# Running sums of a graph layer: one chain of steps in PSUM, or two interleaved chains in SBUF

**Profiler page.** How to read it: one execution, slowest core, us unless ns; L and a number is a source line. 1 busy time by engine, 2 the same in 40 slices (tenths; PEclk the granted TensorE clock), 3 DMA queues, 4 the chain that set the end, 5 groups by cost and what they waited for, 6 DMA issues and landing times. The chain is left out here.

```text
span 10973.1 us, 53360 instructions
## 1 busy us (share of the span) xinstructions
PE 2695.9 (25%) x11750; PEld 2175.0 (20%) x11750; DVE 3743.0 (34%) x7364; ACT 1910.7 (17%) x3038; POOL 6280.8 (57%) x6228
## 2 busy tenths in 40 slices
PE   8341000000300000000300000001725556666564
PEld 6230000000300000000300000001624445555453
DVE  7565555332333333332433333332500111111025
ACT  0111111111411111111411111111101111111112
POOL 0467777765477777776477777775263443333421
PEclk9999999998655555555655555555757777777787
DMA  1445555554555555554555555554521111111127
GB/s 58 145 161 181 193 185 191 192 186 164 174 197 186 189 189 185 186 189 153 189 188 192 187 185 186 192 187 148 168 35 31 32 32 32 39 38 39 31 88 240
DMA packets 586920, 1580.55 MB, mean 144 GB/s; under 512 B 134856, under 2 KB 373780, under 8 KB 548020
## 3 DMA queue, kind: packets, MB, share of 16 engines
q1 hardware_dynamic: 306900, 896.47, 22.4%
q0 software_dynamic: 278608, 668.34, 21.0%
q10 hardware_dynamic: 1296, 14.68, 0.3%
HBM read 819.25 MB, written 759.77 MB: 144 GB/s over the span
## 5 line engine op out<-in xcount | busy, mean ns | idle before, releaser
L890 POOL DMA_INDIRECT acc<-feature_table,staged_indices x4608 | 4741.2, 1029 | 2289.6 <-issue 1871.1
L968 DVE SCALAR_TENSOR_TENSOR ps<-ps,keep_within_node,acc 128x256 f32<-128x256 f32 x4689 | 2309.6, 493 | 3765.1 <-DVE ps L968 1558.7
L1285 POOL DMA_INDIRECT acc<-attention_table,idx x1024 | 973.1, 950 | 1317.5 <-DVEq L1538 984.0
L845 ACT COPY acc<-ps 128x1024 f32<-128x1024 f32 (+1 forms) x787 | 796.6, 1012 | 3693.4 <-DVE ps L968 3228.6
L930 PE MATMUL ps<-work,carry_from_partition 128*128 128x256 f32 x4 | 2.4, 715 | 4397.0 <-ACT work L845 4397.0
L1358 PE MATMUL ps<-work 128*128 128x256 f32 x3136 | 818.1, 407 | 553.1 <-issue 485.6
L1500 DVE TENSOR_TENSOR acc<-ps,work 128x512 f32<-128x512 f32 x196 | 135.4, 691 | 2322.8 <-DMA feature_table<-acc 1295.4
L1368 PE MATMUL ps<-work,onehot 128*128 128x256 f32 x3136 | 782.3, 394 | 507.4 <-issue 506.9
L930 PEld LDWEIGHTS ps<-work,carry_from_partition 128*128 128x128 f32 x4 | 1.0, 313 | 4397.8 <-ACT work L845 4397.8
L1358 PEld LDWEIGHTS ps<-work 128*128 128x128 f32 x3136 | 640.0, 205 | 715.7 <-issue 560.1
L1368 PEld LDWEIGHTS ps<-work,onehot 128*128 128x128 f32 x3136 | 617.0, 197 | 644.6 <-issue 568.7
(11 more groups left out here) (325 smaller groups left out, 2614.5 us busy)
## 6 DMA issues: line engine op xcount, KB each, us to landing
unning_features_of_edges<-acc SPq DMA_DIRECT2D x195, 2048.0 KB
unning_features_of_edges<-work SPq DMA_DIRECT2D x96, 2048.0 KB
acc<-feature_table,staged_indices POOLq DMA_INDIRECT x4608
expert_rows<-acc SPq DMA_DIRECT2D x196, 256.0 KB
onehot<-feature_table SPq DMA_DIRECT2D x147, 256.0 KB
acc<-expert_rows SPq DMA_DIRECT2D x25, 1024.0 KB
feature_table<-acc SPq DMA_DIRECT2D x98, 256.0 KB
work<-expert_rows SPq DMA_DIRECT2D x24, 1024.0 KB, 7.6
```

What stands on the lines that cost most here:

```text
L845: nc.scalar.copy(sums_out[slot][:, 4 * j:4 * j + w].rearrange("p c f -> p (c f)"), ps[:, b:b + 2].rearrange("p a f -> p (a f)")[:, 0:w * D ...
L890: nc.gpsimd.indirect_dma_start(out=rows_in[r][:, k], out_offset=None, in_=table, in_offset=bass.IndirectOffsetOnAxis(ap=staged[:, r, k:k + ...
L968: nc.vector.scalar_tensor_tensor(state[k % HELD], state[(k - 1) % HELD if k else before], keep1[:, c + k:c + k + 1], rows_in[r][:, k], ALU ...
L1285: nc.gpsimd.indirect_dma_start(out=rows[:, i % 2, c], out_offset=None, in_=gat_table, in_offset=bass.IndirectOffsetOnAxis(ap=idx[1][:, i * ...
```

**Old kernel.**

| what | value |
|---|---|
| time, median of 3 runs | 10981.18 us (10974.2 to 10981.29) |
| profiled execution: its time, its span | 10974.9 us, 10973.1 us |
| POOL busy | 6280.8 us, 57% |
| DVE busy | 3743.0 us, 34% |
| ACT busy | 1910.7 us, 17% |
| PE busy | 2695.9 us, 25% |
| bytes read from and written to DRAM | 819.25 MB, 759.77 MB |

**Task.**

```python
def _gcn_layer(x, src, dst, norm, W, b, n_nodes):
    h = x @ W
    msg = h[src] * norm[:, None]
    out = jax.ops.segment_sum(msg, dst, num_segments=n_nodes)
    return out + b
...
x = x + _L0_gnn_ref(_layernorm(x, axis=-1), edge_index, batch0, ...)   # three such layers, GELU between
x = x + _L0_ffn_ref(_layernorm(x, axis=-1)[None], ...)[0]              # graph attention routing, four experts
```

**Patch.** Each partition's run is split into two halves of 782 columns, so there are 256 runs instead of 128. A chunk of 16 columns holds 8 of each half, and the steps alternate between the halves. A step reads its predecessor in the same half, two steps back, and waits for that one alone. DVE writes the running sum into the store buffer itself, and waits for the buffer's earlier store before a chunk. The copies by ACT and the PSUM rows are gone; ACT still stages the indices. There are two leading runs to repair for each partition. The preparation computes `keep`, carries and repair rows for the halves.

```diff
 LAPS = 24
-LAST = (16, 8, 3)
+LAST = (16, 8, 4)
...
-    C1 = -(-E1 // P)
+    H1 = -(-E1 // (2 * P))
+    C1 = 2 * H1
     E1P = P * C1
...
-        carry_from = sb("carry_from_partition", [P, P])
-        fix_at = sb("row_of_leading_run", [P, 1], I32)
+        carry_from = sb("carry_from_run_to_run", [P, 2, 2, P])
+        fix_at = sb("rows_of_leading_runs", [P, 2], I32)
...
-                    link(nc.vector.tensor_copy(prev, ps[:, 4, 0:1]))
-                    link(nc.vector.scalar_tensor_tensor(carry_from[:], ps[:, 3, 0:P], begin[:, 1:2], lower[:], ALU.is_equal, ALU.mult))
+                    nc.vector.tensor_copy(prev[:, 1:2], last[:, 0:1])
+                    link(nc.vector.tensor_copy(prev[:, 0:1], ps[:, 4, 0:1]))
+                    for of in range(2):
+                        for to in range(2):
+                            earlier = lower_or_same if (of, to) == (0, 1) else lower[:]
+                            nc.vector.scalar_tensor_tensor(carry_from[:, of, to], ps[:, 3, to * P:(to + 1) * P],
+                                                           last_node[:, of:of + 1], earlier, ALU.is_equal, ALU.mult)
...
-        state = [ps[:, k // 2, (k % 2) * D:(k % 2 + 1) * D] for k in range(U)]
         spare = onehot[:].rearrange("p a u m -> p (a u m)")
         selfs = spare[:, 0:4 * 2 * D].rearrange("p (r a f) -> p r a f", r=4, a=2)
-        fix, fixed = spare[:, 8 * D:9 * D], spare[:, 9 * D:10 * D]
-        sums_rows = sums_dram[0:E1P].rearrange("(p c) f -> p c f", p=P)
+        fix, fixed = spare[:, 8 * D:10 * D], spare[:, 10 * D:12 * D]
+        sums_rows = sums_dram[0:E1P].rearrange("(p h c) f -> p h c f", p=P, h=2)
+        W = U // 2
+        sources = idx[0][:].rearrange("p (h c) -> p h c", h=2)
+        keeps = keep1[:].rearrange("p (h c) -> p h c", h=2)
+        assert all(size % 4 == 0 for size in LAST)
 
...
                 second.begin()
             sums_out = outs[0:2] if l == 0 else outs
             S = len(sums_out)
-            HELD = 8 if l == 0 else U
-            FREE = HELD // 4
-            HELD_BY = 2 * FREE
...
-            s_stg, s_tick, s_c, s_free = (sem(c + n_) for c in (
-                "indices_staged", "pool_tick", "columns_summed", "four_copied"))
+            s_stg, s_tick, s_c = (sem(c + n_) for c in ("indices_staged", "pool_tick", "columns_summed"))
             s_carry, s_fixd = sem("carries" + n_), sem("fix_done" + n_)
             s_self = [sem(f"own_rows_in{r}" + n_) for r in range(4)]
             s_z, s_zp, s_zt, s_y, s_v, s_u, s_a, s_o = (sem(c + n_) for c in (
             s_xt = sem("x_tail_in" + n_)
 
             tails = [(4 * LAPS + j, j, LAPS, size, 4 * LAPS * U + sum(LAST[:j])) for j, size in enumerate(LAST)]
-            groups = lambda size: -(-size // 4)
-            copies = 4 * 4 * LAPS + sum(groups(size) for size in LAST)
             row_base = [l * 16 * (U * LAPS + sum(t[3] for t in tails if t[1] == r)) for r in range(4)]
             node_base = [l * 32 * len(range(r, PAIRS, 4)) for r in range(4)]
-            final = sums_out[tails[-1][0] % S][:, LAST[-1] - 1]
+            finals = [sums_out[tails[-1][0] % S][:, (h + 1) * LAST[-1] // 2 - 1] for h in range(2)]
             chunks_out = [16 * (1 + len(range(r, 4 * LAPS + len(LAST), S))) for r in range(S)]
 
             with nc.Block() as block:
                 @block.scalar
                 def _(act):
-                    act.sem_inc(s_free, FREE)
-
                     def put(m, r):
-                        nc.scalar.copy(staged[:, r], idx[0][:, bass.ds(m * U, U)]).then_inc(s_stg, 1)
-
-                    def copies_of(begun, slot, uses, size):
-                        for j in range(groups(size)):
-                            w = min(4, size - 4 * j)
-                            act.wait_ge(s_c, begun + (4 * U + 2 + 4 * j + w - (size == LAST[-1] and j == groups(size) - 1)))
-                            if j == 0:
-                                act.wait_ge(s_out[slot], uses * 16 + 16)
-                            b = 2 * (j % FREE)
-                            nc.scalar.copy(sums_out[slot][:, 4 * j:4 * j + w].rearrange("p c f -> p (c f)"),
-                                           ps[:, b:b + 2].rearrange("p a f -> p (a f)")[:, 0:w * D]).then_inc(s_free, 1)
+                        nc.scalar.copy(staged[:, r].rearrange("p (h c) -> p h c", h=2), sources[:, :, bass.ds(m * W, W)]).then_inc(s_stg, 1)
+
                     for m in range(4):
                         put(m, m)
                     with act.Fori(0, LAPS - 1) as g:
                         for r in range(4):
-                            copies_of(g * (4 * U) + r * U, r % S, g * (4 // S) + r // S, U)
+                            act.wait_ge(s_c, g * (4 * U) + (4 * U + 1 + (r + 1) * U))
                             put(g * 4 + (4 + r), r)
-                    for r in range(4):
-                        copies_of((LAPS - 1) * 4 * U + r * U, r % S, (LAPS - 1) * (4 // S) + r // S, U)
-                    for m, r, uses, size, c in tails:
-                        copies_of(c, m % S, m // S, size)
 
...
                         pool.sem_inc(s_tick, 1)
                         pool.wait_ge(s_c, m * U + (U + 1))
                         pool.sem_inc(s_tick, 1)
-                        for k in range(U):
-                            nc.gpsimd.indirect_dma_start(
-                                out=rows_in[r][:, k], out_offset=None, in_=table,
-                                in_offset=bass.IndirectOffsetOnAxis(ap=staged[:, r, k:k + 1], axis=0),
-                            ).then_inc(s_row[r], 16)
+                        for j in range(W):
+                            for k in (j, W + j):
+                                nc.gpsimd.indirect_dma_start(
+                                    out=rows_in[r][:, k], out_offset=None, in_=table,
+                                    in_offset=bass.IndirectOffsetOnAxis(ap=staged[:, r, k:k + 1], axis=0),
+                                ).then_inc(s_row[r], 16)
                     with pool.Fori(0, LAPS) as g:
                         for r in range(4):
                             gather(g * 4 + r, r)
                     for m, r, uses, size, c in tails:
                         pool.wait_ge(s_c, m * U + (U + 1))
-                        for k in range(size):
-                            nc.gpsimd.indirect_dma_start(
-                                out=rows_in[r][:, k], out_offset=None, in_=table,
-                                in_offset=bass.IndirectOffsetOnAxis(ap=idx[0][:, c + k:c + k + 1], axis=0),
-                            ).then_inc(s_row[r], 16)
+                        for j in range(size // 2):
+                            for h in range(2):
+                                nc.gpsimd.indirect_dma_start(
+                                    out=rows_in[r][:, h * size // 2 + j], out_offset=None, in_=table,
+                                    in_offset=bass.IndirectOffsetOnAxis(ap=sources[:, h, c // 2 + j:c // 2 + j + 1], axis=0),
+                                ).then_inc(s_row[r], 16)
 
                     for r in range(S):
                         pool.wait_ge(s_out[r], chunks_out[r])
-                    nc.gpsimd.indirect_dma_start(
-                        out=fix, out_offset=None, in_=sums_dram,
-                        in_offset=bass.IndirectOffsetOnAxis(ap=fix_at[:, 0:1], axis=0)).then_inc(s_fixin, 16)
+                    for h in range(2):
+                        nc.gpsimd.indirect_dma_start(
+                            out=fix[:, h * D:(h + 1) * D], out_offset=None, in_=sums_dram,
+                            in_offset=bass.IndirectOffsetOnAxis(ap=fix_at[:, h:h + 1], axis=0)).then_inc(s_fixin, 16)
                     pool.wait_ge(s_fixd, 1)
-                    nc.gpsimd.indirect_dma_start(
-                        out=sums_dram, out_offset=bass.IndirectOffsetOnAxis(ap=fix_at[:, 0:1], axis=0),
-                        in_=fixed, in_offset=None).then_inc(s_fixo, 16)
-                    pool.wait_ge(s_fixo, 16 * (l + 1))
+                    for h in range(2):
+                        nc.gpsimd.indirect_dma_start(
+                            out=sums_dram, out_offset=bass.IndirectOffsetOnAxis(ap=fix_at[:, h:h + 1], axis=0),
+                            in_=fixed[:, h * D:(h + 1) * D], in_offset=None).then_inc(s_fixo, 16)
+                    pool.wait_ge(s_fixo, 32 * (l + 1))
                     for n in range(PAIRS):
                         if n >= 4:
                             pool.wait_ge(s_node[n % 4], node_base[n % 4] + 32 * (n // 4))
                         second.on_tensor(pe)
                     pe.sem_inc(s_zp, 4)
                     pe.sem_inc(s_y, 4)
-                    pe.wait_ge(s_free, FREE + copies)
-                    nc.tensor.matmul(ps[:, 0, 0:D], carry_from[:], final, start=True, stop=True).then_inc(s_carry, 1)
+                    pe.wait_ge(s_c, 4 * U + 1 + C1)
+                    for to in range(2):
```

(93 more changed lines are left out.)

**Outcome.** The edit hardly moved the run time (+0.33%).

With the change the kernel takes 11013.25 us (median of 12 runs, 10999.0 to 11040.74) against 10978.63 us before (13 runs): a ratio of 1.0033, 95% interval 1.0024 to 1.0042, so 0.3% slower, which is little but beyond the noise. The profiled execution took 11012.37 us, its span 11010.6 us. POOL is busy for 6692.5 us (6280.8 before), DVE for 3338.7 us (3743.0), ACT for 751.4 us (1910.7).

A forecast was written before the change was run, and what follows sets the result against it. It took DVE's wait for its own previous step as the limit, with POOL's pace next; savings of 220 us (layers 1 and 2) and 90 us (layer 0), less 10 us, gave 300 us less: 10680 us, between 10430 and 10970.

The forecast's parts named there:

- I read DVE as the limit: In the three layers, DVE's steps, each waiting for the one before to be written, set the 1.40 us a column.
- POOL's own pace becomes the limit: After the change, POOL's 1.25 us a gather plus 0.08 us for DVE's step gives 1.33 us a column.
- The strongest counter case: Steps wholly in SBUF hold POOL for their whole 0.4 us: 1.65 us a column, 12150 us; slower had chance 0.15.
- The milder one: The DMA queues set the 1.40 us a column, so nothing moves; same had chance 0.08.
- Layer 0 was to save 1563 x 0.06 = 90 us: Layer 0, at 1.37 us a column beside the second graph's sorting, saves about 90 us.
- The ACT copies were off the path: The change takes away 1.2 ms of ACT copies, which lie off the path.
- The second repaired row: Together with the split carries and the extra column, it costs about 10 us.

**Why the prediction was wrong.**

The main cause: the change took away a wait that, in layers 1 and 2, didn't set the pace, and put in its place steps that hold POOL. POOL's gathers set the pace in both kernels, at 16 x 1.25 = 20.0 us for a chunk of 16 plus a surcharge. Before, the surcharge was nothing in the first 220 us of layer 1 and then 2.4 us, in a state in which DVE's and SP's instructions fall on a grid of 0.70 us (the ticks). After, it is 2.2 us in those 220 us and then 2.57 us in the mean, because a burst of 16 steps with two inputs in SBUF lengthens gathers, by up to 2.8 us together. When each step read its running sum from a fixed row in PSUM instead (the sums are then not computed), the gathers beside a burst were no longer lengthened, and 10930 us were measured instead of the changed kernel's 11013 us. The ticks came back with it, so that even this kernel was only 0.4% faster than the one before.

- "I read DVE as the limit ... it idles 0.80 us before the next, mostly behind its own previous step." This is the step that failed. With 15 of 16 DVE steps left out, 16 gathers still took 22.4 us, and in the first 100 us of layer 1 the untouched kernel did 16 chained steps in 8.48 us and then idled for 11.5 us. The 0.80 us were for the most part the ticks, seen from DVE. In the kernel that reads the sum from PSUM, layers 1 and 2 kept their pace when each step was made to wait for the one just before it. The row itself gave a hint: of 3765.1 us idle, 1558.7 us, 41% and not most of it, were put down to DVE's own previous step. The rows that the pace was taken from were all of steady stretches; the start of the layer would have told.
- "POOL's own pace becomes the limit", 1.25 us a column and 0.08 us for DVE. The mechanism was right and its size wrong: the burst of 6.42 us shown lengthened the gathers by 2.8 us, 0.44 us for each us of DVE rather than 0.2, or 0.18 us a column. The 0.2 came from two 0.68 us additions beside one gather; it doesn't scale to 16 operations back to back. On a true 1.25 us, the mean of 2.57 us a chunk gives 1.41 us a column instead of 1.33 us, and no gain over 1.40 us.
- The strongest counter case, POOL held for the whole of each step, gave 12150 us: the right mechanism, but 0.16 to 0.18 us of hold a column, not 0.40 us. The milder one, that the DMA queues set the 1.40 us and nothing moves, named nearly the right outcome for a cause that the runs refute: with the stores left out, traffic fell from 188 to 94 GB/s and the pace stayed at 22.4 us a chunk.
- Layer 0 was to save 1563 x 0.06 = 90 us. The prediction's own 1.37 - 1.33 us gives 0.04 us a column, 63 us, and measured were 0 us: layer 1 begins at 2893 us in both. Here the chain did cost something. With the running sum read from PSUM, layer 1 began at 2847 us when a step waited for the one two back, and at 2891 us when it waited for the one just before (one trace of each). So some 45 us were there to be had in layer 0, and the hold ate them.
- The ACT copies were off the path, as said: 1.2 ms of them went and bought nothing. The second repaired row costs about 1.3 us at each of two places; more than that came back, since DVE no longer lags at a layer's end (POOL waits 10.1 instead of 30.9 us there).

What the Trainium skill states bears on the hold. Its page "SBUF — State Buffer", section "SBUF: two separate sides", says that DVE and GpSimd share a pair of ports as an exclusive lock, taken also by a DVE operation with two SBUF inputs, though only against a GpSimd operation that reads SBUF, and that the other side then fully blocks. The trace agrees in kind: with one input in PSUM the gathers stay at 0.95 us, with both in SBUF they grow to 3.25 us. POOL wasn't blocked for the whole burst, though: two gathers were finished within it, and the measured 2.8 us of 6.42 us is what counts. What a gather reads while it is held, no run shows.

Open: what the ticks are. Shown is that they stay when 15 of 16 DVE steps, DVE's waits within a chunk, the stores or half of the gathered bytes are taken away, that POOL takes 22.4 us a chunk only after eleven chunks at 20.0 us, and that the changed kernel with its 22.2 us stays free of them in layers 1 and 2. The gathers' completion reports are left as a cause, and weren't tried alone; nor was whether the hold, by slowing POOL, keeps the ticks away. A second rival is the recording. In the ticks the trace holds one semaphore update in 0.70 us, 856 in 600 us instead of 5953, and every timed execution here comes with a recorded span and clock. No run separates the kernel from its recording, so whether an unrecorded one would have ticks at all isn't known. If it had none, and the kernel before then stayed at the 20.0 us a chunk of its first 220 us, the change would lose more than was measured.

**What to carry to other kernels.**

Before an engine's wait for itself is taken as the limit, look at the start of the stage, while the buffers fill: there the slower party shows, here DVE was idle for 11.5 us of 20.0 us. DVE work beside POOL's gathers has a price that depends on where its operands lie; one input in PSUM made it free here, and the kernel before had it so. When gaps on several engines are multiples of one length, look for a cause outside one engine's program before removing its waits; here that removal gave nothing in layers 1 and 2. And ask whether the recording can be that cause.

**What the runs showed of the hardware.**

- A gather of 128 rows costs POOL 0.945 us plus 0.30 us. Beside a burst of 16 steps (128x256 f32, two inputs in SBUF, 0.40 us each) it can last 3.25 us; beside the same burst with one input in PSUM, 0.95 us.
- With steps of this shape in a chain in PSUM, one step follows another in 0.53 us; with two chains and an SBUF output, in 0.40 us. With the running sum in PSUM and an SBUF output, it is 0.52 us when each step waits for the one just before it.
- In layer 1 of the kernel before, DVE's steps fall on a grid of 0.70 us some 110 us after the first gather, and most then start 0.70, 1.40 or 2.10 us apart. In the kernel with 48 more additions by SP, these take 0.70 us or more instead of 0.06 us. POOL keeps 20.0 us for 16 gathers for 220 us and then takes 22.4 us, with DMA at 54% (at 33% without the stores), and the trace holds 1.4 semaphore updates per us instead of 9.9. What brings this on is open, the recording of the trace included.
